# Modulating the first layer norm with tokens on partitions, and turning its fp16 halves by DMA

### What does this kernel compute?

```python
def _layernorm(x, axis=-1, eps=1e-05):
    m = jnp.mean(x, axis=axis, keepdims=True)
    v = jnp.var(x, axis=axis, keepdims=True)
    return (x - m) / jnp.sqrt(v + eps)

# x: (4, 2048, 512); D = 512, H = 2048
mod = (_silu(L0_c) @ L0_wmod).reshape(4, 6, 1, -1)
sa, ca, ga, sb, cb, gb = (mod[:, 0], mod[:, 1], mod[:, 2], mod[:, 3], mod[:, 4], mod[:, 5])
...
h = _layernorm(x, axis=-1) * (1 + ca) + sa          # the layer norm that the change touches
x = x + ga * attn(h, Wr, Wk, Wv, Wo, decay, gn_weight, gn_bias)
h = _layernorm(x, axis=-1) * (1 + cb) + sb
x = x + gb * ffn(h, W1, W2, W3)

def attn(x, ...):
    r = jax.nn.sigmoid(jnp.einsum('btd,ed->bte', x, Wr))
    k = jnp.einsum('btd,ed->bte', x, Wk)
    v = jnp.einsum('btd,ed->bte', x, Wv)
    scale = jnp.exp(pos[:, None] * log_decay[None, :])
    state = jnp.cumsum(k * v / jnp.clip(scale, 1e-10, None)[None], axis=1) * scale[None]
    out = r * state
    # normalised over tokens and channels of a batch, times gn_weight, plus gn_bias
    return jnp.einsum('btd,ed->bte', normed, Wo)
# ffn: silu(x W1) * (x W3), a Walsh-Hadamard transform, times W2
```

### What was edited?

For tiles 2 to 15 h is now made with tokens on partitions. The rows 1 + ca and sa of each batch are scaled on VectorE, stored to DRAM once and loaded, spread over all partitions, per batch (`ab_row`). `modulate_rows` takes the place of the normalisation: eight VectorE operations per tile, (x - mean) times the one row, then times rstd plus the other row. ScalarE copies the result to the fp16 high half (`high_rows`, four operations of 512), VectorE subtracts to get the low half (`low_rows`). One `dma_start_transpose` on SyncE's queue turns both halves, 32 blocks of 128x128 fp16, into the buffer `h1t`, whose layout becomes half, token block, channel chunk, token; the products read four blocks of 128 columns from it. SyncE waits for `h1_done` before it issues this, and issues the load of x for tile n + 2 behind it. TensorE waits for the DMA (`h1_in`) before the products of such a tile. Tiles 0 and 1 keep the fp32 transposes on TensorE.

```diff
--- before.py
+++ after.py
@@ -84,13 +84,15 @@
 
 
         w_rkv = place(0, [P, 3 * KC, 2 * D], F16)
-        h1t = [place(24 + 8 * i, [P, KC, 2 * T], F16) for i in range(2)]
+        h1t = [place(24 + 8 * i, [P, 2, TC, KC * P], F16) for i in range(2)]
         xa = place(40, [P, TC, D])
         decay_pow = place(48, [P, KC, T])
         state = place(56, [P, KC, T])
         r_buf = place(64, [P, KC, T])
         kv_buf = place(72, [P, 2, T])
         h_tmp = place(76, [P, KC, T])
+        h_rows = place(76, [P, 2, TC, D], F16)
+        ab_row = place(174, [P, 2, D])
         stage_a = place(86, [P, 2048])
         stage_b = place(94, [P, 2048])
         stage_t = place(102, [P, 2048])
@@ -122,7 +124,7 @@
 
         wmod = [place(118 + 8 * v, [P, KC, D]) for v in range(6)]
         mod_rows = place(192, [P, 6 * D])
-        row_tmp = place(174, [P, 4, D])
+        row_tmp = place(150, [P, 4, D])
         watt_stage = [xr[0], xr[1], stage_a.rearrange("p (a b) -> p a b", a=KC),
                       xr[1]]
         ident = place(206, [P, P])
@@ -222,6 +224,15 @@
 
             return tile.rearrange("p (q two d) -> p two q d", two=2, d=P)[:, h]
 
+        def by_chunk(tile, half, k):
+
+            return tile[:, half, :, P * k:P * (k + 1)]
+
+        def token_blocks(tile):
+
+            return tile.rearrange("p (i t) -> p i t", t=P)
+
+        rows_dram = nc.dram_tensor("rows_scratch", [NB, 2 * D], F32).ap()
         gates_dram = nc.dram_tensor("gates_scratch", [1, NB * D], F32).ap()
         x1_dram = nc.dram_tensor("x1_scratch", [NT, P, TC * D], F32).ap()
         gate_b_dram = nc.dram_tensor("gate_b_scratch", [NB, 2, 2, TC, 64], F32).ap()
@@ -271,6 +282,11 @@
         h1_read = sem("h1_read")
         h1_hi = sem("h1_hi")
         h1_done = sem("h1_done")
+        h1_in = sem("h1_in")
+        rows_done = sem("rows_done")
+        rows_out = sem("rows_out")
+        rows_in = sem("rows_in")
+        ln_row = sem("ln_row")
         v_ready = sem("v_ready")
         k_ready = sem("k_ready")
         r_ready = sem("r_ready")
@@ -392,6 +408,18 @@
                 sp.dma_start(gate_a.rearrange("p b d -> p (b d)"), gates_dram[0:1].to_broadcast([P, NB * D])
                              ).then_inc(gate_a_in, 16)
 
+            def load_rows(b):
+                sp.dma_start(ab_row.rearrange("p v d -> p (v d)"),
+                             rows_dram.rearrange("(one b) d -> b one d", one=1)[b].to_broadcast([P, 2 * D])
+                             ).then_inc(rows_in, 16)
+
+            def rows_out_and_in():
+
+                sp.wait_ge(rows_done, 2)
+                sp.dma_start(rows_dram, mod_rows[0:NB, 0:2 * D]).then_inc(rows_out, 16)
+                sp.wait_ge(rows_out, 16)
+                load_rows(0)
+
             def load_block(i):
 
                 if i < 2:
@@ -423,16 +451,30 @@
                         sp.wait_ge(prep_lo, 2 * 3 * TPB)
                         waits(sp, had_ready, 4 * t)
                         sp.dma_start(stage_a.rearrange("p (a b) -> p a b", a=HC), w2_cols[t]).then_inc(prep2_in, 16)
-                    if prep != "none" and not (last and t >= TPB - 2):
-
-                        sp.wait_ge(t1_ready, KC * (n + 2))
+                    if prep == "max" and t == 0:
+                        sp.wait_ge(t1_ready, KC * 2)
+                        sp.dma_start(xa, x_tiles[2]).then_inc(xa_in, 16)
+                        rows_out_and_in()
+                    elif prep != "none" and not (last and t == TPB - 1):
+
+                        sp.wait_ge(h1_done, KC * (n + 2))
+                        sp.sem_inc(passed, 1)
+                        sp.wait_ge(r_ready, KC * n)
+                        sp.sem_inc(passed, 1)
+                        sp.dma_start_transpose(h1t[(t + 1) % 2].rearrange("p l i (k t) -> p (l i k) t", t=P),
+                                               h_rows.rearrange("p l i d -> p (l i d)")).then_inc(h1_in, 16)
+                    if prep != "none" and not (last and t >= TPB - 2) and not (prep == "max" and t == 0):
                         sp.dma_start(xa, x_tiles[n + 2]).then_inc(xa_in, 16)
+                    if prep != "none" and not last and t == 2:
+                        sp.wait_ge(ln_done, TC * (n + 2))
+                        sp.sem_inc(passed, 1)
+                        load_rows(b + 1)
                     if last and t >= TPB - 2:
 
                         if t == TPB - 2:
-                            sp.wait_ge(t1_ready, KC * NT)
+                            sp.wait_ge(h1_done, KC * NT)
                         else:
-                            sp.wait_ge(h1_done, KC * NT)
+                            sp.wait_ge(h1_in, 16 * (NT - 2))
                         i = t - (TPB - 2)
                         for h in range(2):
                             sp.dma_start(xp[i][h].rearrange("p a b -> p (a b)"), x1_dram[i][:, 2 * D * h:2 * D * (h + 1)]
@@ -760,8 +802,19 @@
                     act.sem_inc(passed, 1)
                     nc.scalar.activation(h_tmp[:, c, :], ps[c][:, :], ACT.Identity, scale=coef(ln_a, norm, b, c),
                                          bias=coef(ln_b, norm, b, c)).then_inc(h1_hi, 1)
-                    nc.scalar.activation(h_next[:, c, 0:T], ps[c][:, :], ACT.Identity, scale=coef(ln_a, norm, b, c),
+                    nc.scalar.activation(by_chunk(h_next, 0, c), token_blocks(ps[c][:, :]), ACT.Identity,
+                                         scale=coef(ln_a, norm, b, c),
                                          bias=coef(ln_b, norm, b, c)).then_inc(h1_read, 1)
+
+            def high_rows(n):
+
+                act.wait_ge(h1_done, KC * n)
+                if not (isinstance(n, int) and n == 2):
+                    act.wait_ge(h1_in, 16 * (n - 2))
+                for i in range(TC):
+                    act.wait_ge(ln_done, TC * n + i + 1)
+                    act.sem_inc(passed, 1)
+                    copy(h_rows[:, 0, i, :], xa[:, i, :]).then_inc(h1_read, 1)
 
             def modulate2(st, kk, j, bank):
 
@@ -917,8 +970,10 @@
                                              ).then_inc(r_read, 1)
                         if c == 0 and prep == "w2" and t > 0:
                             split_w2(t - 1)
-                        if c == 1 and not (last and t == TPB - 1):
-                            modulate1(n + 1, h1t[(t + 1) % 2], 0, b + (t + 1) // TPB)
+                        if c == 1 and prep == "max" and t == 0:
+                            modulate1(1, h1t[1], 0, 0)
+                        elif c == 1 and not (last and t == TPB - 1):
+                            high_rows(n + 1)
                         if c == 1 and prep == "w2" and t > 0:
                             high_t(t - 1)
                         if c == 1 and prep == "max" and t == 1:
@@ -1082,6 +1137,33 @@
                     nc.vector.tensor_scalar(chunk(dst, c), chunk(tile, c), mv[:, 2 * c:2 * c + 1], rstd[:, c:c + 1],
                                             ALU.subtract, ALU.mult).then_inc(done_sem, 1)
 
+            def modulate_rows(tile, b, n):
+
+                dve.wait_ge(rows_in, 16 * (b + 1))
+                dve.sem_inc(passed, 1)
+                for i in range(TC):
+                    nc.vector.scalar_tensor_tensor(out=tile[:, i, :], in0=tile[:, i, :], scalar=mv[:, 2 * i:2 * i + 1],
+                                                   in1=ab_row[:, 1, :], op0=ALU.subtract, op1=ALU.mult).then_inc(ln_row, 1)
+                dve.wait_ge(ln_rstd, n + 1)
+                dve.sem_inc(passed, 1)
+                for i in range(TC):
+                    dve.wait_ge(ln_row, TC * (n - 2) + i + 1)
+                    dve.sem_inc(passed, 1)
+                    nc.vector.scalar_tensor_tensor(out=tile[:, i, :], in0=tile[:, i, :], scalar=rstd[:, i:i + 1],
+                                                   in1=ab_row[:, 0, :], op0=ALU.mult, op1=ALU.add).then_inc(ln_done, 1)
+
+            def low_rows(n):
+
+                for i in range(TC):
+                    dve.wait_ge(h1_read, KC * n + i + 1)
+                    nc.vector.tensor_tensor(h_rows[:, 1, i, :], xa[:, i, :], h_rows[:, 0, i, :], ALU.subtract
+                                            ).then_inc(h1_done, 1)
+
+            def low_chunk(dst, c):
+
+                return nc.vector.tensor_tensor(by_chunk(dst, 1, c), token_blocks(h_tmp[:, c, :]), by_chunk(dst, 0, c),
+                                               ALU.subtract)
+
             def low_half(dst, src):
                 return nc.vector.tensor_tensor(dst[:, T:2 * T], src, dst[:, 0:T], ALU.subtract)
 
@@ -1185,7 +1267,7 @@
                     decay_powers(3)
                     weight_low(0)
                 dve.wait_ge(h1_read, c + 1)
-                low_half(h1t[0][:, c, :], h_tmp[:, c, :]).then_inc(h1_done, 1)
+                low_chunk(h1t[0], c).then_inc(h1_done, 1)
             decay_factors()
             weight_low(1)
             weight_low(2)
@@ -1389,11 +1471,13 @@
```

(61 more changed lines are left out.)

### What does the profiler show before the change?

The page is one execution under the profiler, slowest core; times in us unless marked ns, Lnnn a source line. Parts: engine busy times, 40 slices in busy tenths (PEclk is TensorE's granted clock), DMA queues, the critical chain, the costliest instruction groups (busy, mean ns, idle before and its releaser), DMA issues.

```text
span 2545.7 us, 37405 instructions
## 1 busy us (share of the span) xinstructions
PE 2517.3 (99%) x14480; PEld 1425.6 (56%) x14480; DVE 1807.1 (71%) x2232; ACT 1119.2 (44%) x1618; POOL 961.1 (38%) x692
## 2 busy tenths in 40 slices
PE   7999999999999999999999999999999999999999
PEld 2444444444444746557475665747566574756656
DVE  8988878877776676767567675856767685676655
ACT  3235545445464354435435443443544444353433
POOL 0113435335555334226233423523342352344323
PEclk9999999999999999999999999999999999999999
DMA  7333342535447325323522532352253235324322
GB/s 276 124 133 112 112 174 95 190 128 171 152 163 283 103 102 200 112 89 111 190 101 102 200 112 92 108 200 97 103 193 116 88 108 203 102 102 155 119 84 73
DMA packets 104549, 348.68 MB, mean 137 GB/s; under 512 B 7348, under 2 KB 23092, under 8 KB 96824
## 3 DMA queue, kind: packets, MB, share of 16 engines
q1 hardware_dynamic: 104376, 346.29, 38.6%
HBM read 286.47 MB, written 59.79 MB: 136 GB/s over the span
## 4 chain that ended last, share of the span: by engine, by line
PE 90%; POOL 2%; DMA 1%; issue 1%; ACT 0%; DVE 0%; POOLq 0%; SPq 0%; ACTq 0%; DVEq 0%
PE bank L1773 15%; PE bank L1775 15%; PE bank L1777 15%; PE bank L1852 8%; PE bank L1851 8%; PE bank L1849 8%; PE bank L1566 5%; PE bank L1568 5%; PE bank L1567 5%; PE bank L1574 2%; PE bank L1732 1%; PE bank L1734 1%; PE bank L1733 1%; POOL arena L691 1%; PE bank L1612 1%
## 5 line engine op out<-in xcount | busy, mean ns | idle before, releaser
L1773 PE MATMUL bank<-arena 128*128 128x512 f16 x1792 | 679.2, 379 | 0.1
L1775 PE MATMUL bank<-arena 128*128 128x512 f16 x1792 | 679.2, 379 | 0.0
L1777 PE MATMUL bank<-arena 128*128 128x512 f16 x1792 | 679.2, 379 | 0.0
L751 ACT ACTIVATE arena<-bank 128x512 f32<-128x512 f32 (+1 forms) x502 | 297.2, 597 | 863.4 <-PE bank L1777 697.7
L1852 PE MATMUL bank<-arena 128*128 128x256 f16 x1792 | 488.5, 273 | 0.0
L1849 PE MATMUL bank<-arena 128*128 128x256 f16 x1792 | 488.5, 273 | 0.0
L1851 PE MATMUL bank<-arena 128*128 128x256 f16 x1792 | 488.4, 273 | 0.0
L751 ACT ACTIVATE arena<-arena 128x512 f16<-128x512 f32 (+4 forms) x392 | 356.5, 950 | 118.3 <-DVE arena L1509 39.6
L717 POOL TENSOR_TENSOR arena<-arena 128x512 f32<-128x512 f32 x64 | 95.2, 1487 | 607.8 <-DVE arena L1469 409.1
L1566 PE MATMUL bank<-arena 128*128 128x512 f16 x768 | 291.8, 380 | 5.0 <-DVE arena L1086 4.9
L1777 PEld LDWEIGHTS bank<-arena 128*128 128x128 f16 x1792 | 175.4, 98 | 211.3
(11 more groups left out here) (155 smaller groups left out, 3630.5 us busy)
## 6 DMA issues: line engine op xcount, KB each, us to landing
arena<-w_scratch SPq DMA_DIRECT2D x128, 896.0 KB, 4.6
arena<-w_scratch SPq DMA_DIRECT2D x112, 512.0 KB, 3.4
arena<-x SPq DMA_DIRECT2D x32, 1024.0 KB, 5.7
arena<-x_scratch SPq DMA_DIRECT2D x30, 1024.0 KB, 7.5
x_scratch<-arena SPq DMA_DIRECT2D x16, 1024.0 KB, 3.9
w_scratch<-arena SPq DMA_DIRECT2D x8, 1792.0 KB, 8.7
arena<-w SPq DMA_DIRECT2D x8, 1024.0 KB, 6.6
arena<-w2t SPq DMA_DIRECT2D x8, 1024.0 KB, 8.0
```

Of the source, the lines that this page charges most:

```text
L751: return nc.scalar.activation(dst, src, ACT.Copy, scale=scale)
L1773: nc.tensor.matmul(psum[:, :], buf[:, kk, 2 * w, :], hop[:, h, 2 * kk, :], start=(first and kk == 0), stop=False, skip_group_check=True)
L1775: nc.tensor.matmul(psum[:, :], buf[:, kk, 2 * w, :], hop[:, h, 2 * kk + 1, :], start=False, stop=False, skip_group_check=True)
L1777: end = nc.tensor.matmul(psum[:, :], buf[:, kk, 2 * w + 1, :], hop[:, h, 2 * kk, :], start=False, stop=(last and kk == 1), skip_group_chec ...
```

### How fast was the old version?

| what | value |
|---|---|
| time, median of 3 runs | 2548.15 us (2547.31 to 2548.82) |
| the profiled execution | 2547.54 us, span 2545.7 us |
| TensorE busy | 2517.3 us, 99% of the span |
| VectorE busy | 1807.1 us, 71% |
| ScalarE busy | 1119.2 us, 44% |
| GpSimd busy | 961.1 us, 38% |
| granted clock of TensorE | 0.999 of full speed |
| chain of waits that ended last | 90% TensorE |

### What was expected?

The prediction took TensorE to set the pace in the attention products, up to about 705 us. From 2548 us it took 24.5 for the transposes and added 3 for delayed loads: about 2527 us, range 2519 to 2585.

### Faster or slower?

The edit cost 2.2% of the run time.

| | before | after |
|---|---|---|
| time, median | 2548.23 us (2547.31 to 2548.82) | 2604.8 us (2603.3 to 2606.18) |
| span of the profiled execution | 2545.7 us | 2601.3 us |

The ratio is 1.0224, with a 95% interval of 1.0211 to 1.0237: the change costs 56.6 us. It had been forecast to save about 21.

What follows compares the result with a forecast made beforehand.

Steps and rivals of the forecast that it cites:

- What TensorE is spared: Attention products: sixteen fp32 transposes sit in TensorE's stream; removing them for 14 of 16 tiles saves 14 x 1.75 = 24.5 us.
- How long the DMA transpose takes: Between low halves and next tile's products: window 17.5 us, plain 1 MB load 6.0 us; nearly three times dearer stays hidden.
- the strongest danger: DMA turn in 128x128 blocks takes say 25 us, products wait 7 to 8 us in 14 tiles: about 2630 us; slower 0.30.
- What VectorE gets: Per tile, eight row operations at 0.75 us, about 6 to 7 us, replace 5.57 us; one or two more, under idle time.
- What moves behind the transpose: Next x load, some four microseconds to spare before the statistics, and first batch's stage loads queue behind it: 3 us off gain.

### Why was the prediction wrong?

The prediction forecast 2527 us, 21 less than before; the kernel took 2604.8, 56.6 more (ratio 1.0224, interval 1.0211 to 1.0237).

**The main cause.** The change closed a loop through the single buffer of x and lengthened it at two places at once. The next load of x may start only when VectorE has made the low halves, and it is issued on SyncE behind the DMA transpose, which holds that queue for 4.8 us. VectorE meanwhile does eight row operations per tile in place of four. From one landing of x to the next this took 45.9 to 46.8 us in nearly every tile of batches 1 and 2, where TensorE has 41.5 us of work. In the first batch the stage loads, pieces of the weights whose maxima VectorE takes, stand behind the transpose too, and VectorE waited 9.9 and 11.6 us for them. In the profiled executions 26.8 us of the loss lie in tiles 1 to 3 of the first batch, 17.8 in the eight tiles of batches 1 and 2, and 8.3 in tiles 12 to 14. Put apart on the chip: with the x load and the stage loads issued ahead of the transpose the changed kernel took 2565.1 us (39.7 less); with four VectorE operations for eight (scale and shift of tiles 2 to 15 left out) and the queue as changed it took 2572.1 (32.7 less); with both 2537.2 (67.6 less, and 10.7 faster than the kernel before). Neither alone undoes the loss. Their sum, 72.4 us, is near the 67.6, but not stage by stage. In the first batch the order of the loads gave most (15.4 us, the four operations 3.9, both 20.6); in batches 1 and 2 the four operations gave more (25.8 us, the order of the loads 18.9, both 32.1).

**What TensorE is spared: right.** The prediction took out 14 groups of fp32 transposes of 1.75 us, 24.5 us in all. With both causes removed the eight tiles of batches 1 and 2 were 14.3 us shorter than before, against 8 x 1.75 = 14.0. Products that read four strided blocks of 128 columns started 0.216 us apart, as before.

**How long the DMA transpose takes: right, but not what mattered.** The prediction gave the transpose a window of 17.5 us after the low halves, and named as the strongest danger a transpose of some 25 us. It landed in 6.8 us (median of 14); a plain copy of the same bytes in its place landed in 5.3. So the 2630 us forecast for that danger are near the measured time by chance, as its mechanism did not occur. The Trainium skill, Advanced Engine Details and Errata, section X-Bar Transpose (TRN2), says that transposing DMAs are as fast as ordinary ones; by these two landings the transpose took about a quarter longer. The Trainium skill, VectorE: DVE Perf Modes, section The three transpose paths, lists 1309 ns for one block of 128x128 bf16; an estimate from that figure, 32 such in a row, would be 41.9 us, and the trace shows 32 blocks in 6.8 us, so that price does not add up block by block here. Only in the first batch, where a tile is short, did products wait for it, 3.2 us in the changed kernel.

**What VectorE gets: the first step that failed.** The prediction set the added work of the eight operations at one or two microseconds a tile, less than VectorE's idle time. It compared eight operations at 0.75 us with the 5.6 us that the four normalising operations took in one tile. But that tile was one in which GpSimd ran beside them. In the first batch the four took 1.92 us and the eight 5.45; in batches 1 and 2 the four took 5.7 and the eight 9.5. So the addition is 3.5 to 3.8 us in every tile, two to four times the term. With the loads ahead of the transpose, VectorE's work from tile to tile, small gaps between its operations included, was 42.7 us against TensorE's 41.5: the idle time was used up.

**What moves behind the transpose: the second step that failed.** The prediction saw that the load of x and the stage loads move behind it, gave x some four microseconds to spare, and took 3 us off the gain for all of it. It left out that the issue alone holds SyncE for 4.8 us (the x load was issued 5.2 us after the low halves were done, more than the four), and that the delay isn't paid once: the late load makes VectorE late, the late VectorE makes the low halves late, and these make the next load late. A spare time read in one tile of the kernel before says nothing of that. Putting these loads ahead gave back 39.7 us, not 3.

**What the prediction did not count: the clock.** When TensorE waited, its granted clock fell, to 0.50 behind a wait of 4.81 us, and matmuls started 0.43 us apart instead of 0.216. 73 of them in the changed kernel, from 60 us on, are 15.6 us on top of the waits; in the kernel before there were none in that stretch.

**What stays open.** With both causes removed the kernel still misses the full 24.5 us by 13.8. By the profiled executions the miss is 15.5 us, and 11.4 of them lie in the first batch (105.6 us for tiles 1 to 3, where before less 3 x 1.75 would be 94.2): products waited 8.6 us for the transpose in all, whose issue took 7 to 8 us with the load of x ahead of it. No run put it at another place or on another queue. Another 3.6 us lie in tiles 12 to 14 (143.3 us, where before less 3 x 1.75 would be 139.7), and no run looked into them.

### What carries over to other kernels?

Before a transfer or an operation moves, write down the loop that its buffer closes (what must end before the next load may start, and what that load lets start) and compare its length with the bottleneck engine's period; a slack read from one tile holds only if the change leaves that loop open. Count a large DMA transpose with its time on the issuing queue as well as its landing, and put loads that don't need it ahead of it; here that gave back 39.7 us, though it made the hold longer (some 7 us or more in place of 4.8). Take an operation's price from every stage in which it runs, since what runs beside it can change it threefold.

### What did the runs show of the hardware?

- A DMA transpose of 1 MB (32 blocks of 128x128 fp16) held SyncE's queue for 4.7 to 5.0 us in 12 of 14 tiles, a plain copy of the same size for about 0.5 us in 13 of 14. With a 1 MB load issued just ahead of it, the hold was 6.5 to 9.2 us in nearly all tiles, and 4.9 us for the last transpose of the same kernels, which has no such load ahead of it.
- Four VectorE operations of 128x512 fp32 (subtract and multiply by two columns) took 1.92 us in tiles where GpSimd did nothing beside them and 5.7 us where it worked on 128x512 fp32 tiles; four scalar-tensor-tensor operations took 2.72 and 5.76 us.
